# Batched gate products, one transposition for the log norms, block-form queries and a reordered second mixer in an eight-core decoder layer

### Which function is being tuned?

```
gate_in = concatenate([q, k, v], axis=-1)
ig = transpose(gate_in @ igate_w.T + igate_b, (0, 2, 1))
fg = transpose(gate_in @ fgate_w.T + fgate_b, (0, 2, 1))
log_f_cum = cumsum(log_sigmoid(fg), axis=-1)
log_fg_mat = log_f_cum[:, :, :, None] - log_f_cum[:, :, None, :]
log_D = where(ltr, log_fg_mat + ig[:, :, None, :], -inf)
max_log_D = max(log_D, axis=-1, keepdims=True)
D = exp(log_D - max_log_D)
qk = einsum('bhsd,bhtd->bhst', qh, kh) / sqrt(float32(dh))
C = qk * D
normalizer = maximum(abs(sum(C, axis=-1, keepdims=True)), exp(-max_log_D))
h = einsum('bhst,bhtd->bhsd', C / (normalizer + EPS_BACKEND), vh)
h_norm = (h - mean) / sqrt(var + EPS_NORM) * norm_w
x = layernorm(x + h_norm)
```

### What was edited?

The forget and input gates of a tile become one product with 16 columns; the input gates reach the rows as a product of a token-major copy (`igc`) with the identity. The `ctx` part of tile 0 moves ahead of the convolution. Scores use the keys as they are against queries laid out by head (`qbd`, made on VectorE from PSUM), one 512-column product for each unit. The log norms are taken with heads on rows, and one transposition brings both tiles' exponentials and the old weights to tokens. The head scale is a power on GpSimd in place of a logarithm, an exponential and a refinement step. The lists of all engines are reordered.

```diff
 # TensorE
+            gate_inputs(0)                       # ahead of the convolution
...
-            for t in range(T):
-                te.matmul(forget(t), ones[0:NH], f_bias[:], start=True, stop=False)
-                te.matmul(gate_rows(t), i_bias[:].rearrange("p a h -> p (a h)"), ones[0:NH], start=True, stop=False)
-                for c in range(KC):
-                    te.matmul(forget(t), cx_t[:, c, tile], gw_ctx[:, c, 0:NH], start=False, stop=False)
-                    te.matmul(gate_rows(t), gw_ctx[:, c, I_ROW:], cx_t[:, c, tile], start=False, stop=False)
-            keep_awake(XT[1], 2)
+            def gate_inputs(t):
+                te.matmul(forget(t), ones[0:NH], gate_bias[:].rearrange("p a h -> p (a h)"), start=True, stop=False)
+                for c in range(KC):
+                    te.matmul(forget(t), cx_t[:, c, t * P:(t + 1) * P], gate_ctx[:, c].rearrange("p a h -> p (a h)"),
+                              start=False, stop=False)
+            gate_inputs(1)
+            keep_awake(ROWS[1], 3)
...
-                for c in range(KC):
-                    te.matmul(gate_rows(t), gw[:, c, I_ROW:], q_t[:, c, tile], start=False, stop=False)
+            def gate_rows(t):
+                o = ps[0:TR, ROWS[t], 0:P]
+                pe.wait_ge(s_ig, t + 1)
+                te.matmul(o, igc[:, t].rearrange("p a h -> p (a h)"), ident[:], start=True, stop=False)
...
-                for i in range(HG):
-                    last_ = te.matmul(ps[:, SCORES[t][hg], i * P:(i + 1) * P], kbd[:, hg, i, tile], q_t[:, hg, tile],
-                                      start=True, stop=True)
+                pe.wait_ge(s_qbd, u + 1)
+                te.matmul(ps[:, SCORES[t][hg], :], cx_t[:, hg, t * P:(t + 1) * P],
+                          qbd[:, t, hg].rearrange("p h n -> p (h n)"), start=True, stop=True).then_inc(s_qk, 1)
...
-            log_norms(0)
             numerators(0)
+            log_decays(2)
             numerators(1).then_inc(s_num, 1)
+            te.transpose(ps[:, TURNED, 0:TR], to_turn[:], ident[0:TR, 0:TR]).then_inc(s_turned, 1)
+            log_decays(3)
             scores(3)
-            log_decays(2)
-            log_decays(3)
-            log_norms(1)
 # VectorE
+            def block_queries(t):
+                for c in range(KC):
+                    v.tensor_tensor(qbd[:, t, c], turned(XT, t)[:, c].unsqueeze(1).broadcast_to([P, HG, P]),
+                                    head_cols[:].unsqueeze(2).broadcast_to([P, HG, P]), ALU.mult).then_inc(s_qbd, 1)
...
             norm_floor_of(0)
-            block_state(0)
             sum_squares(0)
             variance(0)
-            block_state(1)
-            head_scale(0)
+            weigh(2)
             scale_heads(0)
             residual2(0)
             spread2(0)
             mean_variance(2, 0)
             add_eps(2, 0)
-            weigh(2)
+            block_state(0)
+            block_state(1)
+            weigh(3)
             normalise2(0)
-            weigh(3)
 # GpSimd
+            def head_scale(t):
+                pool.wait_ge(s_n[t], 2)
+                gp.tensor_tensor(rr[:, t], hv[:, t], minus_half[:].broadcast_to([P, NH]), ALU.pow).then_inc(s_rr, 1)
+            expert_lo(1, (0,))
+            head_scale(0)
             rsqrt(2, 0)
-            expert_lo(2, (0, 1))
+            expert_lo(1, (1, 2))
+            head_scale(1)
             rsqrt(2, 1)
-            expert_lo(2, (2,))
-            for e in range(3, NE + 1):
+            for e in range(2, NE + 1):
                 expert_lo(e)
 # ScalarE
             squares(1)
             x2_hi(0)
-            head_guess(1)
+            expert_hi(2)
+            x2_hi(1)
             expert_hi(3)
-            x2_hi(1)
             expert_hi(4)
```

More of the change, by code:

```diff
@@ L48 @@
 GA = I_ROW + GR
+NF = 2 * LO
+TR = NF + NH
 C_LOGDT, C_DSKIP, C_BIN, C_LNG, C_LNB, C_ALOG, C_GB = 0, 2, 4, 8, 10, 12, 44
@@ L92, in build @@
     ones = sb("ones", [GR, P])
-    f_bias, i_bias = sb("f_bias", [NH, NH]), sb("i_bias", [NH, GR // NH, NH])
+    gate_bias = sb("gate_bias", [NH, 2, NH])
     to_here = sb("to_here", [P, P])
     all_before = sb("all_before", [P, P])
-    minus_ident = sb("minus_ident", [NH, NH])
     future = sb("future", [P, P], BF16)
@@ L120, in build @@
     ctb = sb("ctb", [P, T, D])
-    kbd = sb("kbd", [P, KC, HG, S])
+    qbd = sb("qbd", [P, T, KC, HG, P])
     stats = sb("stats", [P, T, 6])
@@ L146, in build @@
     x1 = sb("x1", [P, T, D])
-    gw_ctx = sb("gw_ctx", [P, KC, GA])
+    gate_q, gate_ctx = sb("gate_q", [P, KC, 2, NH]), sb("gate_ctx", [P, KC, 2, NH])
     q_t = sb("q_t", [P, KC, S])
     fe, fl, fm = (sb(n, [P, T, NH]) for n in ("fe", "fl", "fm"))
-    ls = sb("ls", [P, T, GR // NH, NH])
+    ls = sb("ls", [P, T, TR // NH, NH])
+    igc = sb("igc", [P, T, TR // NH, NH])
     mx = sb("mx", [GR, S])
@@ L154, in build @@
     mh = sb("mh", [GR, S], F32R)
-    minus_last = sb("minus_last", [NH, 1])
-    old_w, new_w = sb("old_w", [NH, P]), sb("new_w", [NH, P])
+    minus_last = sb("minus_last", [GR, 1])
+    log_norm = sb("log_norm", [TR, P])
+    to_turn = sb("to_turn", [TR, P])
+    new_w = sb("new_w", [NH, P])
     dec = sb("dec", [P, len(UNITS), HG * P])
@@ L168, in build @@
     ssum = sb("ssum", [P, T, NH])
-    lnv, guess, rr = (sb(n, [P, T, NH]) for n in ("lnv", "guess", "rr"))
+    hv, rr = (sb(n, [P, T, NH]) for n in ("hv", "rr"))
     acc = sb("acc", [P, T, D])
@@ L189, in build @@
     BP_COL = 64
-    F_BANK, ROWS, SCORES, DECAY, NUM = (4, 5), (6, 7), ((0, 1), (2, 3)), (4, 5), ((6, 7), (0, 1))
-    STATE, E_COL = (0, 1), HG * DV
-    W_BANK, L_BANK = 3, 4
+    F_BANK, ROWS, SCORES, DECAY, NUM = (6, 7), (4, 5), ((2, 3), (0, 1)), (6, 7), ((4, 5), (0, 1))
+    STATE, E_COL, TURNED = (2, 3), HG * DV, 2
     HN_COL, TMP_COL = HG * DV, HG * DV + P
@@ L227, in sem @@
         return nc.alloc_semaphore(name)
-    s_col, s_x, s_win, s_row, s_sw, s_wc, s_wout, s_cxt, s_ctb, s_kbd = (
-        sem(f"loaded_{n}") for n in ("col", "x", "win", "row", "small_weights", "wc", "wout", "ctx_t", "ctx", "keys"))
+    s_col, s_x, s_win, s_row, s_sw, s_wc, s_wout, s_cxt, s_ctb = (
+        sem(f"loaded_{n}") for n in ("col", "x", "win", "row", "small_weights", "wc", "wout", "ctx_t", "ctx"))
     s_raw = [sem(f"loaded_expert{e}") for e in range(NE + 1)]
@@ L254, in build @@
     ln = [{k: sem(f"ln{i}_{k}") for k in ("stats", "aggr", "vareps", "rstd", "normed")} for i in range(4)]
[L257 to L265, removed]
+    (s_gw, s_x1t, s_q, s_qbd, s_f, s_fm, s_fe, s_fl, s_ig, s_ls, s_rows, s_mx, s_gh, s_gl, s_mh, s_ml, s_last,
+     s_lnorm, s_ow, s_nw, s_qk, s_lnd, s_dec, s_c, s_turned, s_emrow, s_em, s_kw, s_st, s_qe, s_vs, s_vm,
+     s_vc, s_num, s_fl2, s_sq, s_ssum, s_rr, s_hn, s_r2) = (
+        sem(n) for n in ("gate_weights", "x1_turned", "q_copied", "q_blocked",
+                         "forget_logits", "f_min", "f_exp", "f_ln", "input_gates", "log_forget", "gate_rows", "row_max",
+                         "g_hi", "g_lo", "max_hi", "max_lo", "minus_last_max", "log_norms", "old_weights", "new_weights",
+                         "scores", "log_decays", "decays", "weighted_scores", "rows_turned", "exp_neg_max_rows",
+                         "exp_neg_max", "keys_weighted", "state_summed", "queries_weighted", "v_summed",
+                         "v_mean", "v_centred", "numerators", "floor_squared", "squares", "squares_summed",
                          "head_scale", "head_normed", "residual2"))
@@ L299, in _ @@
             sp.dma_start(ctb[:], ctx.rearrange("(t p) d -> p t d", p=P)).then_inc(s_ctb, 16)
[L301 to L304, removed]
             for e in range(NE + 1):
@@ L352, in _ @@
                 rsqrt(0, t)
-            gp.memset(kbd[:], 0.0).then_inc(s_kz, 1)
+            gp.memset(igc[:], 0.0).then_inc(s_cleared, 1)
             pool.wait_ge(s_sw, 16)
-            gp.tensor_tensor(gw_ctx[:], gw[:, KC:2 * KC, :], gw[:, 2 * KC:3 * KC, :], ALU.add).then_inc(s_gwc, 1)
+            for i, first in enumerate((0, I_ROW)):
+                gate = slice(first, first + NH)
+                gp.tensor_tensor(gate_ctx[:, :, i], gw[:, KC:2 * KC, gate], gw[:, 2 * KC:3 * KC, gate], ALU.add)\
+                    .then_inc(s_gw, 1)
+                gp.tensor_copy(gate_q[:, :, i], gw[:, 0:KC, gate]).then_inc(s_gw, 1)
             gp.memset(ones[:], 1.0).then_inc(s_ones, 1)
@@ L395, in _ @@
                                  norm_w_row.rearrange("p (h d) -> p h d", h=NH), ALU.mult).then_inc(s_vc, 1)
-            expert_lo(0)
+            expert_lo(0, (0,))
             gp.tensor_copy(wr2[:, :, 0, :], wr).then_inc(s_wr, 1)
@@ L463, in _, with gate_hi, max_hi, exp_norm_rows @@
             expert_hi(0, (0,))
-            for t in range(T):
+            def gate_hi(t):
+                act.wait_ge(s_rows, t + 1)
+                sc.activation(gh[:, t * P:(t + 1) * P], ps[0:GR, ROWS[t], 0:P], ACT.Copy).then_inc(s_gh, 1)
+            def max_hi(t):
```

(163 more changed lines are left out.)

27 lines of the change are left out of this document (6 added, 21 removed).

### What does the profiler show before the change?

How to read it: one execution, slowest core, us unless ns; L and a number is a source line. 1 busy time by engine, 2 the same in 40 slices (tenths; PEclk the granted TensorE clock), 3 DMA queues, 4 the chain that set the end, 5 groups by cost and what they waited for, 6 DMA issues and landing times.

```text
span 109.7 us, 1580 instructions; the slowest of 8 cores (97.8 to 109.7 us)
## 1 busy us (share of the span) xinstructions
PE 95.3 (87%) x529; PEld 78.6 (72%) x529; DVE 59.2 (54%) x178; ACT 41.5 (38%) x105; POOL 41.5 (38%) x72
## 2 busy tenths in 40 slices
PE   5968895999999999999969994499799999999900
PEld 2265584766787778996659943399699979999900
DVE  2399658671017112111189047349977866767781
ACT  4180849200434702510342346464328285243300
POOL 5129750343013630291001900999306749000030
PEclk9999999999555555556955569958999999999998
DMA  1997098899400016002400000080000000000002
GB/s 22 202 251 276 16 238 176 276 320 320 200 7 0 0 34 256 0 6 92 195 0 0 0 0 0 9 267 11 0 6 0 0 0 0 9 0 0 0 0 96
DMA packets 3656, 9.01 MB, mean 82 GB/s; under 512 B 560, under 2 KB 1984, under 8 KB 3648
## 3 DMA queue, kind: packets, MB, share of 16 engines
q1 hardware_dynamic: 3648, 8.91, 27.0%
HBM read 8.63 MB, written 0.28 MB: 81 GB/s over the span
## 4 chain that ended last, share of the span: by engine, by line
PE 58%; DVE 25%; ACT 6%; issue 4%; DMA 3%; POOL 1%; POOLq 0%; DVEq 0%
PE ps L1114 7%; PE ps L1137 7%; PE ps L1228 3%; PE ps L1229 3%; DMA col<-in_cols 3%; PE ps L1234 3%; PE ps L995 2%; PE ps L950 2%; ACT hh L541 2%; PE ps L1195 2%; DVE hbuf L860 2%; PE ps L952 2%; PE ps L1099 2%; PE ps L951 2%; PE ps L1096 2%
## 5 line engine op out<-in xcount | busy, mean ns | idle before, releaser
L381 POOL TENSOR_TENSOR wl<-raw,wh 128x512 fp32r<-128x512 f32 x21 | 26.5, 1287 | 25.0 <-ACT wh L437 25.0
L346 POOL TENSOR_TENSOR rstd<-rstd,minus_half 128x1 f32<-128x1 f32 x8 | 4.4, 554 | 33.5 <-DVE rstd L568 33.4
L1228 PE MATMUL ps<-xh,wh 128*128 128x256 f32 x56 | 14.6, 291 | 0.5 <-ACT xh L519 0.5
L1229 PE MATMUL ps<-xh,wl 128*128 128x256 f32 x56 | 14.5, 289 | 0.0
L437 ACT ACTIVATE wh<-raw 128x512 fp32r<-128x512 f32 x21 | 11.7, 617 | 0.0
L1228 PEld LDWEIGHTS ps<-xh,wh 128*128 128x128 f32 x56 | 11.1, 198 | 0.7 <-ACT xh L519 0.7
L1229 PEld LDWEIGHTS ps<-xh,wl 128*128 128x128 f32 x56 | 11.1, 198 | 0.0
L541 ACT ACTIVATE hh<-hbuf 128x256 fp32r<-128x256 f32 x14 | 5.8, 418 | 13.8 <-DVE hbuf L860 13.8
L957 PE MATMUL ps<-still 128*128 128x512 bf16 x25 | 8.8, 506 | 1.3 <-DVE still L575 1.3
L864 DVE TENSOR_TENSOR hl<-hbuf,hh 128x256 fp32r<-128x256 f32 x14 | 6.3, 455 | 6.0 <-ACT hh L541 6.0
L1234 PE MATMUL ps<-xl,wh 128*128 128x256 f32 x56 | 9.4, 292 | 0.0
(11 more groups left out here) (211 smaller groups left out, 183.2 us busy)
## 6 DMA issues: line engine op xcount, KB each, us to landing
raw<-in_moe_w SPq DMA_DIRECT2D x7, 768.0 KB, 7.6
win<-in_win_t SPq DMA_DIRECT2D x1, 512.0 KB, 6.3
toep<-arev SPq DMA_DIRECT2D x2, 256.0 KB, 3.3
sw<-in_smallw SPq DMA_DIRECT2D x1, 334.0 KB, 7.0
row<-in_rows SPq DMA_DIRECT2D x1, 259.0 KB, 6.8
x_tm<-in_x SPq DMA_DIRECT2D x1, 256.0 KB, 4.1
cx_t<-in_ctx_t SPq DMA_DIRECT2D x1, 256.0 KB, 6.7
wout<-in_wout_t SPq DMA_DIRECT2D x1, 256.0 KB, 6.9
```

Of the source, the lines that this page charges most:

```text
L381: gp.tensor_tensor(wl[e][:, m], raw[:, e % RAW_SLOTS, m], wh[e][:, m].bitcast(F32), ALU.subtract).then_inc(s_wl, 1)
L1228: te.matmul(o, wh[e][:, m, c, fs], xh[:, c, :], start=m + c == 0, stop=False)
L1229: te.matmul(o, wl[e][:, m, c, fs], xh[:, c, :], start=False, stop=False)
```

### How fast was the old version?

| what | before |
|---|---|
| time, median of 2 (lowest, highest) | 108.15 us (104.51, 111.79) |
| profiled execution, its time and its slowest core's span | 111.4 us, 109.7 us (core 3) |
| spans of the eight cores | 97.8 to 109.7 us |
| busy in that span: PE, DVE, ACT, POOL | 87%, 54%, 38%, 38% |
| chain that ended last: PE, DVE, ACT | 58%, 25%, 6% |
| core 3, 28.5 to 32.5 us: PE busy, granted clock | 4.00 us of 4.00, 0.50 |
| core 3, 36.9 to 43.5 us: PE busy, granted clock | 6.60 us of 6.60, 0.50 |
| core 3, 54.0 to 59.5 us: PE busy, granted clock | 4.66 us of 5.50, 0.54 |
| core 6, 28.5 to 32.5 us: PE busy, granted clock | 3.97 us of 4.00, 1.00 |
| core 3, first `lnv` to the end of `rr` of tile 1 | 65.52 to 66.57 us |
| POOL `expert_lo` (L381) | 21 of 1,287 ns |

### Faster or slower?

Faster: a run takes 12.1% less time than it did.

The kernel took 99.84 us, the median of 11 runs (97.02 to 103.53), against 110.8 us for the kernel before, the median of 10 (104.51 to 111.79). The ratio of the two is 0.8786, 95% interval 0.8675 to 0.8896; it is taken over the runs that the comparison did not leave out as disturbed, while the medians are over all. The profiled execution took 99.37 us, its slowest core 97.6 us.

The account below looks back on a forecast made before the run. It took TensorE at half clock as the second mixer's bound. Gains summed to 7.5 us (some 5.5 at full clock), less 1 us for added work; 104.51 less 5 to 6.5 us gave 98.5 us, range 94.5 to 102.5.

Parts of the forecast that it names:

- can move either way: TensorE's granted clock: could rise or fall; fewer narrow products should not lower it; no us given.
- The base: Starting time of the forecast: 104.51 us, the lower of the two times before, less 5 to 6.5 us.
- The 5.5 us at full clock: Sum of all gains if TensorE runs at full clock, some 5.5 us, against 7.5 us at half clock.
- the 1 us taken off: Allowance for added work: VectorE's four products, GpSimd's in-order power behind a weight split, ScalarE's one more expert split.
- The sign that the forecast leaned on: Core 6 of the kernel before kept its clock and ended at 97.8 us.
- The turn of x1, 2.2 us: Second mixer: gate products on ctx hold TensorE until 27.31 though x1 was normed at 25.02; about 2.2 us gained.
- The query part of the input gates, 1.0 us for both tiles: Second mixer: 1.01 us for each tile becomes one identity product of half that; 1.0 us gained.
- Scores, four times 0.2 us: Four scores of 2.00 us become single products; only exposed loads go, 0.2 us each, 0.8 us gained.
- The old weights and log norms as one transposition: Transposition of old weights (0.52 us) and both log norms (twice about 1.05) become one transposition; 2.1 us gained.
- Filling the wait for the state, 1 us: TensorE waited for the blocked state before 56.29; log decays moved forward fill part of it, 1 us gained.
- The head scale, 0.4 us gained: Five steps, 1.05 us on tile 1's path, become a GpSimd power of about 0.6 us; 0.4 us gained.
- an estimate of 2.4: Added VectorE work: four 128x512 products from PSUM, an estimated 2.4 us, mostly under TensorE.

### Why the time was forecast rightly, and its reason was not

**The main cause is TensorE's clock.** Before, twelve narrow fp32 products (8 columns, or 40 rows, in turn) stood between the output projection and the turn of x1. Over the last of them, or within half a microsecond behind them, the granted clock fell from 1.00 to 0.50 in seven of eight cores, between 24.5 and 27.5 us; in four it came back at 35 to 37 us, and in three it stayed there to about 50 us, through the TensorE-bound part of the second mixer. The change shortened that stretch to three products, and the clock held to 36 us in all eight cores. Four measurements show it. With the same twelve products put back into the new kernel, and its own three moved behind the turn, it took 109.16 us in place of 99.84, and the clock fell again, on four of the eight cores of the profiled execution. With nine of the twelve in the old kernel replaced by wide products of the same TensorE time, which leaves out part of the gates, it took 106.57 against 111.42, and the clock held to 36 us. With the twelve left out of the old kernel it took 103.64 against 110.5. With wide products of about 3 us put into the new kernel, which delay the turn, it took 104.44, though one core of the profiled execution had lost the clock ahead of them. So of the 11 us, 7 hang on those products in the old kernel and 9 in the new. In the old one 5 of the 7 are the clock. The other 2 agree with the earlier turn, but the times behind them spread over 5 us.

The forecast had the clock as something that "can move either way", said that fewer narrow products should not lower it, and gave it no term; of those products only the earlier turn of x1 was priced. That is the step that failed: the term it put at nothing was worth 4.9 us of the time, 4.2 us on the middle core (the median of the spans of all cores in all runs). The Trainium skill, TensorE: Matmul & The Clock Gate, Part 1, says that the throttled state is the default and that the gate goes by how busy TensorE has been. The trace does not bear that out for busy time as the profile counts it: on core 3 the fall came at the end of 4.00 us with TensorE busy for all 4.00, so busy time in the profile alone does not tell whether the clock holds.

**The base.** It was 104.51 us, the lower of two measured times. Of the ten runs of the kernel before in the comparison four took 104.51 to 106.3 us and six over 110. Beside the experiments it took over 110 us in 13 of 14: in each of the 13 a core or more had a span of 108.3 us or longer, as cores have that lose the clock until 50 us. The base was 6 us low and the gain of 5 to 6.5 us was 5 us short of the real 11; the two errors cancelled, and that 98.5 came out near 99.84 is luck. (The 5.5 us at full clock, less the 1 us taken off, is 4.5 and not 5.) The sign that the forecast leaned on, core 6 ending at 97.8 us with its clock kept, was of the right kind, but that core too was low from 43 to 53 us.

**The turn of x1, 2.2 us: right.** The second half of x1 was normed at 25.02 us and turned at 27.31, 2.3 us later. Now TensorE waits 0.3 us for it, and the delay put back with wide products cost the middle core 2.7 us.

**The query part of the input gates, 1.0 us for both tiles: right at the low clock only.** At 1.2 GHz, in the new kernel with the twelve products put back, the identity product took 0.43 to 0.52 us on the chain in place of 1.01. At 2.4 GHz it took 0.22 to 0.44 where the old products took 0.56.

**Scores, four times 0.2 us: right at the low clock only.** At 1.2 GHz one product of 512 columns took 1.71 us (the new kernel with the twelve products put back) where four took 2.00. At 2.4 GHz it took 1.05 (0.86 the first) where four took 1.09. As the clock held through the first three, the term was nearly nothing.

**The old weights and log norms as one transposition: right.** It took 0.08 us on the chain of the slowest core (0.23 us by itself), where at the low clock of core 3 the separate products took 0.52 us for the weights and 1.05 and 1.18 us for the log norms. TensorE now waits 0.3 us for the exponential of the old weights.

**Filling the wait for the state, 1 us: wrong.** By the waits, TensorE stood idle for the blocked state and its queries for only 0.7 to 1.2 us before, and for 2.2 us after on six of eight cores: the wait grew. The two cores without it, 5 and 6, had been at the low clock since about 37 us. The lines are of core 6 before and core 3 after; what waited, for what, us, times, longest:

```profile
PE ps L1195 <- DVE qe L753: 1.0, 1, 1.0
PE ps L1169 <- DVE qe L772: 2.2, 1, 2.2
```

With tile 0's norm first, the state stands behind the power and the layer norm's statistics on VectorE, in order.

**The head scale, 0.4 us gained: wrong in sign.** The power of 128x8 values on GpSimd took 1.66 us, not the 0.6 that was taken over from the power of one column (0.55 us); the five steps that it replaced took 1.05. It was on the chain for both tiles: put back alone, the old steps brought the time to 98.01 us and the middle core from 95.05 to 93.9, the 1.2 us of two tiles.

**What came with it.** VectorE's four products for the queries by head took 0.69 us each, 2.7 us in all against an estimate of 2.4. In the expert stage three microseconds of weight splits on ScalarE now stand on the chain of three of the eight cores, 3 among them, and core 3's TensorE waited 1.0 us for a split of GpSimd. From the second transposition into that stage to the end it is 41.3 us on core 3 after and 39.9 us on core 6 before. These are read from the traces and were not tried alone.

**The rest of the change is the smaller part.** With the twelve products in both kernels the times were 109.16 and 110.5 us (middle core 102.1 and 102.9). With none of them in the old one and the three in the new they were 103.64 and 99.84 (97.4 and 95.05). So all the rest, the power's loss included, is worth 1 to 4 us, 0.8 to 2.4 on the middle core, from four to eleven runs each that spread over 5 to 7 us. The forecast's terms for it add up to 5.3 us at the low clock and some 3.3 at the full one, less the 1 us taken off. Left open is which property of the twelve products lowers the clock, and why it does so on some cores only: core 6 before and four cores of the new kernel with the twelve put back kept it. Nine more products of nearly the same kind beside the new kernel's three, 3.5 us in all, with 16 columns in place of 8 and not in turn, left it up to 36 us in all eight cores and gave 103.31 us.

### What carries over to other kernels?

Price the granted clock of a stretch before its instructions: look where it falls, at what TensorE did just before, and on how many cores. The twelve products with few columns counted as busy in the profile, and the 10 to 24 us behind them ran at half clock. Read the base from the spans of all cores: when the slowest of eight sets the time, a fall that hits each core only sometimes hits the time in most runs. Before an elementwise function is moved to GpSimd for fewer steps, take its time at the real number of columns, not at one column.

### What did the runs show of the hardware that was not expected?

- On core 3 of the kernel before the granted clock fell to 0.50 at the end of a stretch in which TensorE was busy without a gap (4.00 of 4.00 us). It stayed there for 10.25 us on four cores and some 24 us on three, with TensorE idle for no more than 0.14 us of either.
- In the profiled execution of the kernel before, the core without the fall at 26 us had a span of 97.8 us, the four with a return near 36 us 102.0 to 103.7, and the three with a return near 50 us 108.1 to 109.7.
- With the same twelve products put back into the new kernel, the clock fell while they ran on four cores and held on the other four of one execution.
- A GpSimd power took 0.55 us for 128x1 values and 1.66 for 128x8, about 0.16 us for each further column.
